# Attention and feed-forward layer on eight cores: key tiles taken from wide to narrow, the last head group finished by token halves, the first normalisation spread over tiles and engines, and two blocks made one

## The chip, the cores and the metric

One Trainium2 chip, eight NeuronCores, one program on all of them. The time is the device time of the slowest core in microseconds, for one execution of the whole layer.

## The reference

One transformer layer on 2048 tokens of 512 features: causal attention with 16 heads of 32 features, ternary weights and rotary positions, then a feed-forward of inner size 2048 with int8 weights, each followed by a residual and a layer norm.

```python
q, k, v = (split_heads(_bitlinear(x, w)) for w in (w_q, w_k, w_v))
q, k = _apply_rope(q, cos, sin), _apply_rope(k, cos, sin)
scores = jnp.einsum('bhqd,bhkd->bhqk', q, k) * scale
scores = jnp.where(causal[None, None], -jnp.inf, scores)
y = jnp.einsum('bhqk,bhkd->bhqd', jax.nn.softmax(scores, axis=-1), v)
x = _layernorm(x + _bitlinear(y, w_o), axis=-1)
gate = jax.nn.silu(_qmatmul(x, w_gate, s_gate))
x = _layernorm(x + _qmatmul(gate * _qmatmul(x, w_up, s_up), w_down, s_down), axis=-1)
```

`_bitlinear` multiplies by the weights rounded to -s, 0 or s, where s is the mean magnitude of 128 inputs.

## The kernel before

Core c owns the 256 queries c, c+8, c+16 and so on, so that all cores have the same share of the causal triangle. Each computes keys and values for all 2048 tokens. There are three blocks, and at the end of a block all engines meet. The order of the work on each engine is written out by hand, and semaphores join them.

**Projection** (`project_program`) makes queries, keys and values, and the maximum of each score row for the softmax. Keys and queries are split in two parts (`_hi`, `_lo`) for the precision of the product. Keys go to memory (`store_keys`) and come back in another layout (`load_keys`), in four blocks of 512 tokens, into six slots `k_slots`.

**Attention** (`attention_program`) works through G = 4 groups of four heads, each in NJ = 16 key tiles of 128 tokens: 64 steps, numbered e. Key tile j is seen by the queries from 16j on, that is by `width(j)` = 256 - 16j of them: 256 for tile 0, 16 for tile 15. TensorE computes the scores of the four heads for all 256 queries and adds a mask (L835, L840), ScalarE takes the exp of the seen part into one of PR = 4 buffers `probs` (L940), TensorE multiplies it by the values (L857), in the four column strips of its array, and VectorE adds it to `acc` (L961, L964), from which the softmax's denominators come. The scores have S3 = 3 pairs of banks. Steps go in pairs: scores of e+2 and e+3, then the values of e and e+1. The exp of step e waits for the add and the value step of e-4, since it overwrites their buffer; the scores of e wait for the exp of e-3.

The order of the tiles within a group is `ORDER`: 0, 1, 15, 2, 14, 3, ... 9, 8, so that a wide tile stands beside a narrow one and every later pair has 240 queries in sum. `BLOCKS`, `FIRST_USE`, `LAST_USE` and the order of the key loads follow from it.

After a group, `sums` (L866) multiplies `acc` by ones, VectorE inverts the sums in two halves (L977) and divides (L984), ScalarE and GpSimd split the result (L930, L806). This stands within the next group: the inversions at tiles 2 and 4, the division at 6, the split at 9 and 11. The output weights are quantised on the way, one quarter at each step of `SUM_AT`: magnitude and sign on ScalarE (L918, L922), mean on TensorE (L876), scale and mask on VectorE (L969, L971), product on GpSimd (L796), split on ScalarE (L926) and GpSimd (L801). Two copies of tail rows (`TAIL_AT`, L994) stand at tiles 2 and 4 of the first group. In the last group VectorE also casts the first gate and up quarters of feed-forward weights in four halves (`CAST_AT`, L1001) at tiles 5, 7, 9 and 11.

After the last exp TensorE adds the residual by a product with the identity (L901), computes the sums of the last group for all 256 queries, and the output projection: three products for each of four groups and two token tiles, 24 of 512 columns (L895). The products of the last group wait for `y_lo` of all 256 queries.

**Feed-forward** (`feed_forward_program`): VectorE takes the statistics of both token tiles (L1206 to L1212), GpSimd raises to the power -0.5 (L1099), VectorE normalises (L1216), TensorE turns (L1118), ScalarE and VectorE split (L1175, L1222). TensorE runs idle products meanwhile (12 and 5, L1125). Then 16 steps of gate, up and down (L1136, L1146), with casts of further weights on ScalarE (L1170) and VectorE (L1198); scaling, a second layer norm and the store end the program. The idle products and the casts use no result of the normalisation.

## Time and profile before

| what | us |
|---|---|
| median of three runs (lowest, highest) | 302.37 (301.42, 303.48) |
| the profiled execution | 301.62 |
| its span, slowest core | 299.7 |
| spans of the eight cores | 297.7 to 299.7 |
| TensorE busy in the span | 270.6 (90%) |
| VectorE, ScalarE, GpSimd busy | 215.1, 134.1, 116.4 |

The span runs from the first to the last instruction of a core; the execution's own time has some 2 us of start and end around it. Busy time is an average over the stages, which have different limits, so it doesn't tell what a stage waits for: for that the windows, the waits and the timeline are read.

### The profile page before, as it was taken

What the parts mean: (1) busy time and instruction counts of PE and PEld (TensorE: products, weight loads), DVE (VectorE), ACT (ScalarE), POOL (GpSimd) and SP (SyncE); (2) the same over time, 40 slices, a digit from 0 to 9 for tenths busy, and PEclk for the clock granted to TensorE, in tenths of its full rate; (3) what the DMA queues carried; (4) which work ended last, traced back from release to release, by engine and by line L of the source; (5) the groups of instructions that cost most, each with busy time, mean ns of one, the idle gap of its engine ahead of it and who ended that gap; (6) DMA issues with size and microseconds to landing.
All of it is one profiled execution on the core that took longest, in us unless ns stands there. A gap on an engine that the chain in (4) does not pass through costs nothing. (4 is left out here: it accounts for less than half of the span.)

```text
span 299.7 us, 5352 instructions; the slowest of 8 cores (297.7 to 299.7 us)
## 1 busy us (share of the span) xinstructions
PE 270.6 (90%) x2011; PEld 206.2 (69%) x2011; DVE 215.1 (72%) x330; ACT 134.1 (45%) x223; POOL 116.4 (39%) x109
## 2 busy tenths in 40 slices
PE   0789799989899999999989989999998999999980
PEld 0267577878567777776867767777674777999960
DVE  0499278969999899995546999999898554531125
ACT  1786384157220221254346755667653356233220
POOL 2369267599650059656000150321310014432223
PEclk9999999999999999999999999999999999999997
DMA  6964804277299932579979779999400000000001
GB/s 84 312 200 80 241 32 128 83 300 263 25 370 214 259 118 105 211 188 285 334 173 249 212 208 280 266 240 254 132 2 0 0 2 0 0 2 1 2 0 70
DMA packets 15001, 44.41 MB, mean 148 GB/s; under 512 B 1952, under 2 KB 2464, under 8 KB 13216
## 3 DMA queue, kind: packets, MB, share of 16 engines
q1 hardware_dynamic: 14976, 44.07, 51.9%
q8 instruction: 16, 0.26, 0.4%
q14 instruction: 9, 0.07, 0.1%
HBM read 29.38 MB, written 14.68 MB: 147 GB/s over the span
## 5 line engine op out<-in xcount | busy, mean ns | idle before, releaser
L940 ACT ACTIVATE at_probs<-ps 128x1024 f32<-128x1024 f32 (+7 forms) x64 | 39.0, 623 | 26.5 <-DVE at_acc L964 14.8
L964 DVE TENSOR_TENSOR at_acc<-at_probs,at_acc 128x960 f32<-128x960 f32 (+14 forms) x60 | 46.1, 769 | 4.8 <-DVE at_acc L964 0.5
L658 DVE TENSOR_TENSOR pj_run_max<-ps,pj_run_max 128x960 f32<-128x960 f32 (+14 forms) x60 | 39.8, 686 | 6.8 <-PE ps L446 6.2
L330 POOL TENSOR_TENSOR pj_rotated<-pj_rotated,pj_turned 128x512 f32<-128x512 f32 (+1 forms) x20 | 24.8, 1239 | 35.7 <-DVE pj_turned L646 35.6
L399 PE MATMUL ps<-wv_hi,xt_hi 128*128 128x512 f32 x64 | 29.9, 467 | 1.7 <-DVE wv_lo L615 1.7
L441 PE MATMUL ps<-pj_q_diag,pj_k_hi 128*128 128x256 f32 (+8 forms) x100 | 27.8, 345 | 2.1 <-DVE pj_run_max L654 1.2
L1236 DVE SCALAR_TENSOR_TENSOR v_all<-ps,s_gu,v_all 128x256 f32<-128x256 f32 x16 | 7.7, 484 | 30.1 <-PE ps L1136 28.5
L399 PE MATMUL ps<-xt_hi,wk_hi 128*128 128x512 f32 x64 | 28.2, 441 | 0.8 <-issue 0.8
L1106 POOL TENSOR_TENSOR ff_fuse_lo<-v_all,ff_fuse_hi 128x256 fp32r<-128x256 f32 x16 | 15.0, 936 | 35.0 <-ACT ff_fuse_hi L1190 35.0
L537 ACT ACTIVATE pj_k_hi<-pj_rotated 128x512 fp32r<-128x512 f32 x16 | 10.1, 633 | 39.0 <-POOL pj_rotated L330 39.0
L796 POOL TENSOR_TENSOR at_w_abs<-at_w_abs,at_w_sign 128x512 f32<-128x512 f32 x4 | 5.5, 1366 | 53.4 <-DVE at_w_abs L971 53.4
L399 PE MATMUL ps<-wv_lo,xt_hi 128*128 128x512 f32 x64 | 25.2, 393 | 0.0
L399 PE MATMUL ps<-xt_hi,wk_lo 128*128 128x512 f32 x64 | 25.1, 393 | 0.0
L314 POOL TENSOR_TENSOR v_all<-v_all,pj_run_max 128x512 f32<-128x512 f32 x12 | 16.8, 1397 | 21.5 <-DVE v_all L609 21.4
L399 PE MATMUL ps<-wv_hi,xt_lo 128*128 128x512 f32 x64 | 25.1, 391 | 0.0
L399 PE MATMUL ps<-xt_lo,wk_hi 128*128 128x512 f32 x64 | 25.0, 391 | 0.0
L441 PEld LDWEIGHTS ps<-pj_q_diag,pj_k_hi 128*128 128x128 f32 x100 | 18.4, 188 | 8.0 <-DVE pj_run_max L658 3.0
L384 PE MATMUL ps<-v_all,mean_of 128*128 128x512 f32 x24 | 14.2, 688 | 10.2 <-ACT v_all L501 10.2
L857 PE MATMUL ps<-at_probs,v_all 128*32 128x256 f32 (+15 forms) x512 | 22.4, 287 | 0.9 <-ACT at_probs L940 0.9
L525 ACT ACTIVATE v_all<-ps 128x512 f32<-128x512 f32 x16 | 9.3, 591 | 26.8 <-PE ps L399 26.7
L344 POOL TENSOR_TENSOR pj_k_lo<-pj_rotated,pj_k_hi 128x512 fp32r<-128x512 f32 x16 | 21.1, 1327 | 0.0
L399 PEld LDWEIGHTS ps<-wv_hi,xt_hi 128*128 128x128 f32 x64 | 12.1, 189 | 5.7 <-DVE wv_lo L615 3.5
(164 smaller groups left out, 656.7 us busy)
## 6 DMA issues: line engine op xcount, KB each, us to landing
parts<-pj_k_hi SPq DMA_DIRECT2D x32, 256.0 KB, 6.1
parts<-pj_k_lo SPq DMA_DIRECT2D x16, 256.0 KB, 5.9
xt_hi<-parts SPq DMA_DIRECT2D x5, 768.0 KB, 10.7
xt_lo<-parts SPq DMA_DIRECT2D x5, 768.0 KB, 13.5
v_all<-w_t SPq DMA_DIRECT2D x12, 256.0 KB, 8.7
x_raw<-x_t SPq DMA_DIRECT2D x6, 512.0 KB, 6.7
w_i<-w_ffn SPq DMA_DIRECT2D x4, 768.0 KB, 12.7
wk_hi<-parts SPq DMA_DIRECT2D x3, 768.0 KB, 12.6
```

Source lines behind the costliest of these rows:

```text
L314: nc.gpsimd.tensor_tensor(w_abs[:, n % 4, :], w_abs[:, n % 4, :], w_sign[:, n % 4, :], ALU.mult).then_inc(quant_done, 1)
L330: nc.gpsimd.tensor_tensor(rotated[:, u % 3, 0:w], rotated[:, u % 3, 0:w], turned[:, u % 2, 0:w], ALU.add).then_inc(rope_done, 1)
L344: nc.gpsimd.tensor_tensor(to, rotated[:, u % 3, 0:w], hi.bitcast(F32), ALU.subtract).then_inc(split_lo, 1)
L384: nc.tensor.matmul(ps[:, 4 + n % 4, :], mean_of[:], w_abs[:, n % 4, :], start=True, stop=True).then_inc(mean_ready, 1)
L399: last = nc.tensor.matmul(to, lhs, rhs, start=(k == 0 and n == 0), stop=(k == KC - 1 and n == 2))
L441: nc.tensor.matmul(to, keys, q_diag[:, n * heads:(n + 1) * heads, g, TQ - made:], start=True, stop=False)
L537: nc.scalar.activation(k_hi[:, (b % 2) * G + g, :], rotated[:, u % 3, :], ACT.Copy).then_inc(split_hi, 1)
L658: nc.vector.tensor_tensor(there, here, there, ALU.max).then_inc(max_taken, 1)
L857: last = nc.tensor.matmul(ps_y[rows, g % 2, 0, seen(e)], v_all[:, j, g * P + h * HD:g * P + (h + 1) * HD], probs[:, e % PR, h, seen(e)], s ...
L940: nc.scalar.activation(to, here[:, :, :, seen(e)], ACT.Exp, scale=SCALE).then_inc(exp_done, 1)
L964: nc.vector.tensor_tensor(a, p, a, ALU.add).then_inc(added, 1)
L1106: nc.gpsimd.tensor_tensor(fuse_lo[:, o % 2, :], fuse[:, o % 2, :], fuse_hi[:, o % 2, :].bitcast(F32), ALU.subtract).then_inc(fuse_lo_done, 1)
```

## The change

- `ORDER` is 0 to 15: widest tile first. The blocks of keys are loaded in order 0, 1, 2, 3, and the load of the block that is wanted third waits only for what it reads.
- `SUM_AT` and what follows it, the inversions and divisions move to the narrow half of a group (7, 8, 9; in the last group 5, 6, 7). ScalarE's split follows at 11, in the last group at 9.
- The four early casts go from VectorE to ScalarE, behind tiles 8, 10, 12, 14 of the last group.
- Tiles 8 to 15 are seen by none of the first 128 queries. In the last group the value steps of tiles 0 to 7 and of 8 to 15 therefore go to two banks, and the first 128 queries get their sums, inverse, division and split within the group (`divide_first`, `high_of_last`, `low_of_first`). Of the other 128 the early part is kept aside (`keep_early_half`) and the late one added at the end.
- The output projection goes by tokens: all of the first 128, then the second 128 in two halves of 256 columns, in three banks, each with its residual inside. 12 products of 512 columns and 24 of 256, where 24 of 512 were.
- The first token tile is normalised while the second is projected. The second tile's statistics are taken in halves and joined; VectorE normalises one half and ScalarE the other (`shift`, `x1_by_act`). Splits and turns go by these three parts, and the first gate product waits for two parts, its third key quarter for all.
- Both programs are one block. `x1t`, `fuse` and `rest` lie in buffers of attention that are free by then, and the feed-forward weights are placed in another order. The idle products are 8 and 1.
- The steps of the feed-forward from the first gate on are as before.

```diff
-ORDER = [0, 1] + [j for pair in zip(range(NJ - 1, NJ // 2, -1), range(2, NJ // 2 + 1)) for j in pair]
+ORDER = list(range(NJ))
...
-SUM_AT = {3: 0, 9: 1, NJ + 9: 2, 2 * NJ + 9: 3}
+SUM_AT = {5: 0, 11: 1, NJ + 12: 2, 2 * NJ + 12: 3}
...
-CAST_AT = {(G - 1) * NJ + 5 + 2 * n: n for n in range(4)}
+LAST = (G - 1) * NJ
+CAST_AT = {LAST + 8 + 2 * n: n for n in range(4)}
...
+        parts_of_o = [(0, slice(0, C)), (1, slice(0, C // 2)), (1, slice(C // 2, C))]
+        o_banks = [ps_all[:, n, 0:cols.stop - cols.start] for n, (_, cols) in enumerate(parts_of_o)]
...
+                    if e == LAST + NJ // 2:
+
+                        pe.wait_ge(y_done, G - 1)
...
+                    to, begin, end = g % 2, 0, NJ - 1
+                    if g == G - 1 and i < NJ // 2:
+                        end = NJ // 2 - 1
+                    elif g == G - 1:
+                        to, begin = G % 2, NJ // 2
...
+                    if pair == LAST + 8:
+
+                        sums(G - 1, (G - 1) % 2, first, pair)
...
                 pe.wait_ge(exp_done, NE)
+                pe.wait_ge(w_lo_done, KC)
+                pe.wait_ge(y_lo_done, G - 1)
+                out_products(0, 0)
+                pe.wait_ge(halves_added, 1)
+                sums(G - 1, (G - 1) % 2, second, NE)
+                out_products(0, 1)
+                out_products(0, 2)
                 pe.wait_ge(io_loaded, 16 * (w_ffn.shape[0] + 3))
-                for t in range(QT):
-                    nc.tensor.matmul(ps_o[:, t, :], ident[:], x_res[:, t, :], start=True, stop=False)
-                sums(G - 1)
...
+                residual(0)
                 pe.wait_ge(y_lo_done, G)
...
+                out_products(0, G - 1).then_inc(o_ready, 1)
+                for n in (1, 2):
+                    for k in range(G - 1):
+                        out_products(n, k)
+                    residual(n)
+                    pe.wait_ge(y_lo_last, 1)
+                    out_products(n, G - 1).then_inc(o_ready, 1)
+                turn(0)
+                pe.wait_ge(cast_by_act, len(CAST_AT))
+                idle_products(8)
+                turn(1)
+                turn(2)
+                idle_products(1)
...
+                act.wait_ge(rstd_done, QT)
+                act.wait_ge(shifted, 1)
+                nc.scalar.activation(x1[:, 1, parts_of_o[2][1]], o_banks[2], ACT.Identity, scale=rstd[:, 1:2],
+                                     bias=shift[:, 0:1]).then_inc(x1_by_act, 1)
+                high_tokens(1)
+                high_tokens(2)
...
+                statistics(0, o_banks[0], o_ready, 1)
+                moments(0, slice(0, 1))
+                variance(0)
+                normalise(0, x1[:, 0, :], o_banks[0], x1_by_dve)
+                statistics(1, o_banks[1], o_ready, 2)
+                statistics(2, o_banks[2], o_ready, 3)
+                moments(1, slice(1, 3))
+                variance(1)
+                low_tokens(0)
+                dve.wait_ge(rstd_done, QT)
...
+                normalise(1, x1[:, 1, parts_of_o[1][1]], o_banks[1], x1_by_dve)
+                low_tokens(1)
+                low_tokens(2)
```

VectorE at the end of the last group, before. `at_acc` is the sum of the exps, 128x4x112 means four heads of 112 queries; L977 inverts, L984 divides, L1009 is the split.

```order
L1001 CAST xt_lo<-w_i 128x1024
L964 TENSOR_TENSOR at_acc<-at_probs,at_acc 128x4x96
L964 TENSOR_TENSOR at_acc<-at_probs,at_acc 128x4x144
L964 TENSOR_TENSOR at_acc<-at_probs,at_acc 128x4x112
L964 TENSOR_TENSOR at_acc<-at_probs,at_acc 128x4x128
L977 RECIPROCAL at_inv<-ps 128x128 x2
L984 TENSOR_TENSOR at_y<-ps,at_inv 128x256
L1009 TENSOR_TENSOR q_lo<-at_y,q_hi 128x256
```

The same place after the change (L1227 inverts, L1233 and L1249 divide, L1239 and L1244 keep and add the halves of the second 128 queries):

```order
L1203 TENSOR_TENSOR at_acc<-at_probs,at_acc 128x4x96
L1227 RECIPROCAL at_inv<-ps 128x128
L1203 TENSOR_TENSOR at_acc<-at_probs,at_acc 128x4x80
L1233 TENSOR_TENSOR at_y<-ps,at_inv 128x128
L1203 TENSOR_TENSOR at_acc<-at_probs,at_acc 128x4x64
L1239 COPY at_y_early<-ps 128x128
L1203 TENSOR_TENSOR at_acc<-at_probs,at_acc 128x4x48
L1203 TENSOR_TENSOR at_acc<-at_probs,at_acc 128x4x32
L1203 TENSOR_TENSOR at_acc<-at_probs,at_acc 128x4x16
L1244 TENSOR_TENSOR at_y_early<-ps,at_y_early 128x128
L1227 RECIPROCAL at_inv<-ps 128x128
L1249 TENSOR_TENSOR at_y<-at_y_early,at_inv 128x128
```

The casts are gone from this row, one of two inversions and the first division moved in among the adds, and the last three adds are the narrowest.

ScalarE in the last tiles before:

```order
L940 ACTIVATE at_probs<-ps 128x4x96
L940 ACTIVATE at_probs<-ps 128x4x144
L940 ACTIVATE at_probs<-ps 128x4x112
L940 ACTIVATE at_probs<-ps 128x4x128
L930 ACTIVATE q_hi<-at_y 128x256
```

And after (`xt_hi` and `xt_lo` are the places of the cast weights, `q_hi` is where the result's high part lies):

```order
L1153 ACTIVATE at_probs<-ps 128x4x112
L1117 ACTIVATE q_hi<-at_y 128x256
L1153 ACTIVATE at_probs<-ps 128x4x96
L1133 ACTIVATE xt_hi<-w_i 128x1024
L1153 ACTIVATE at_probs<-ps 128x4x80
L1153 ACTIVATE at_probs<-ps 128x4x64
L1133 ACTIVATE xt_lo<-w_i 128x1024
L1153 ACTIVATE at_probs<-ps 128x4x48
L1153 ACTIVATE at_probs<-ps 128x4x32
L1133 ACTIVATE xt_lo<-w_i 128x1024
L1153 ACTIVATE at_probs<-ps 128x4x16
L1124 ACTIVATE q_hi<-at_y 128x128 x2
```

A cast of 1024 elements now stands between every second pair of exps.

TensorE from the last value steps to the projection, before (L857 values, L901 residual, L866 sums, L895 projection):

```order
L857 MATMUL ps<-at_probs,v_all 32x112 x4
L857 MATMUL ps<-at_probs,v_all 32x128 x4
L901 MATMUL ps<-x_res,ident 128x512 x2
L866 MATMUL ps<-at_acc,ones 32x256 x4
L895 MATMUL ps<-wv_hi,q_hi 128x512
L895 MATMUL ps<-wv_hi,q_lo 128x512
L895 MATMUL ps<-wv_lo,q_hi 128x512
```

After (L964 values, L1008 projection, L974 sums, L1014 residual):

```order
L964 MATMUL ps<-at_probs,v_all 32x16 x4
L1008 MATMUL ps<-wv_hi,q_hi 128x512
L1008 MATMUL ps<-wv_hi,q_lo 128x512
L1008 MATMUL ps<-wv_lo,q_hi 128x512
L974 MATMUL ps<-at_acc,ones 32x128 x4
L1008 MATMUL ps<-wv_hi,q_hi 128x512
L1008 MATMUL ps<-wv_hi,q_lo 128x512
L1008 MATMUL ps<-wv_lo,q_hi 128x512
L1008 MATMUL ps<-wv_hi,q_hi 128x512
L1008 MATMUL ps<-wv_hi,q_lo 128x512
L1008 MATMUL ps<-wv_lo,q_hi 128x512
L1014 MATMUL ps<-x_res,ident 128x512
```

The sums cover half the queries and come behind the first three projection products, and the residual stands inside the projection.

## Rows read from the trace of the kernel before

**Rows 1.** Windows: stretch, its length, then busy time and count of each engine.

```profile
194.30:211.50 17.20, 17.07 (x233) 12.38 (x232) 16.10 (x21) 11.36 (x20) 4.47 (x3) 1.00 1.03 249
...
228.40:237.70 9.30, 8.65 (x44) 5.42 (x44) 5.00 (x8) 0.42 (x1) 0.00 (x0) 1.00 0.00 0
237.70:243.50 5.80, 5.35 (x25) 3.85 (x25) 4.84 (x10) 4.49 (x5) 1.21 (x3) 1.00 0.00 0
243.50:299.70 56.20, 46.58 (x320) 42.50 (x320) 20.45 (x34) 17.68 (x34) 17.79 (x19) 0.96 0.03 10
```

**Rows 2.** Waits in 157 to 229 us: total, times, longest.

```profile
ACT at_probs L940 <- DVE at_acc L964: 14.8, 20, 1.5
```

**Rows 3.** Groups by shape in 157 to 229 us: busy us, mean ns, idle before.

```profile
L977 DVE RECIPROCAL at_inv<-ps 128x128 f32<-128x128 f32 x6 | 5.7, 951 | 0.0
...
L964 DVE TENSOR_TENSOR at_acc<-at_probs,at_acc 128x640 f32<-128x640 f32 x4 | 6.0, 1497 | 0.4
L964 DVE TENSOR_TENSOR at_acc<-at_probs,at_acc 128x960 f32<-128x960 f32 x4 | 4.6, 1158 | 0.5 <-ACT at_probs L940 0.2
L964 DVE TENSOR_TENSOR at_acc<-at_probs,at_acc 128x64 f32<-128x64 f32 x4 | 0.9, 225 | 0.4
L940 ACT ACTIVATE at_probs<-ps 128x1024 f32<-128x1024 f32 x4 | 4.1, 1026 | 3.8 <-PE ps L840 2.4 <-DVE at_acc L964 1.4
L940 ACT ACTIVATE at_probs<-ps 128x64 f32<-128x64 f32 x4 | 0.9, 220 | 0.0
```

**Rows 4.** Timeline of TensorE, group boundary and two balanced pairs: start, us, instruction.

```profile
196.14 1.24 PE L857 MATMUL ps<-at_probs,v_all 128*32 128x256 f32 x16
197.20 0.61 PE L866 MATMUL ps<-at_acc,ones 128*32 128x256 f32 x8
197.74 0.74 PE L835 MATMUL ps<-q_stack,wk_lo 100*128 100x256 f32 x4
...
216.99 0.65 PE L857 MATMUL ps<-at_probs,v_all 128*32 128x16 f32 x16
217.57 0.74 PE L835 MATMUL ps<-q_stack,xt_lo 100*128 100x256 f32 x4
...
219.47 0.74 PE L835 MATMUL ps<-q_stack,xt_lo 100*128 100x256 f32 x4
```

**Rows 5.** Timeline, end of group 0: scores of tile 18, exp of 16, scores of 19.

```profile
176.51 0.74 PE L835 MATMUL ps<-q_stack,xt_lo 100*128 100x256 f32 x4
177.05 1.02 ACT L940 ACTIVATE at_probs<-ps 128x1024 f32<-128x1024 f32 x1 [0.95 <-DVE at_acc L964]
...
178.13 0.74 PE L835 MATMUL ps<-q_stack,xt_hi 100*128 100x256 f32 x4 [0.83 <-ACT at_probs L940]
```

**Rows 6.** Timeline from the last exp to the last projection product.

```profile
227.75 0.60 ACT L940 ACTIVATE at_probs<-ps 128x512 f32<-128x512 f32 x1 [0.39 <-DVE at_acc L964]
228.16 2.94 DVE L964 TENSOR_TENSOR at_acc<-at_probs,at_acc 128x384 f32<-128x384 f32 x4
...
228.76 1.98 PE L901 MATMUL ps<-x_res,ident 128*128 128x512 f32 x4
...
231.15 0.64 PE L866 MATMUL ps<-at_acc,ones 128*32 128x256 f32 x8 [0.41 <-DVE at_acc L964]
...
231.72 0.50 PE L895 MATMUL ps<-wv_hi,q_hi 128*128 128x512 f32 x1
...
237.07 0.39 PE L895 MATMUL ps<-wv_lo,q_hi 128*128 128x512 f32 x1
```

**Rows 7.** Timeline of the first normalisation, to the first gate product.

```profile
237.76 0.70 DVE L1206 BATCH_NORM_STATS2 ff_stats<-ps 128x6 f32<-128x512 f32 x1 [2.76 <-PEq L773]
...
239.12 1.90 ACT L1170 ACTIVATE ff_rest<-w_i 128x2048 fp32r<-128x2048 int8 x1
...
239.79 1.57 DVE L1216 TENSOR_SCALAR v_all<-ps,ff_mean_var,ff_rstd 128x512 f32<-128x512 f32 x2
...
240.64 1.42 PE L1118 MATMUL ps<-ident,v_all 128*128 128x128 f32 x8
...
243.57 0.36 PE L1136 MATMUL ps<-ff_x1t_hi,xt_hi 128*128 128x256 f32 x1 [0.35 <-DVE ff_x1t_lo L1222]
```

484 lines of the change are left out of this document (257 added, 227 removed).

## The prediction, made before the changed kernel was run

> **What bounds the kernel now.** The windows over the stages came first [rows 1]. Attention ends at 228.4 us, the output projection at 237.7, the first normalisation at 243.5, the feed-forward at 299.7. In a middle attention group TensorE is busy 17.07 of 17.20 us and VectorE 16.10: TensorE sets the pace, and VectorE has about 1 us to spare. The feed-forward's 56.2 us and the projections ahead of attention run instructions that the change leaves alone. What can move is attention and the 15 us between its last exp and the first gate product.
>
> The groups by shape [rows 3] give what a key tile costs each engine. An exp takes 1.026 us on 1024 elements and 0.220 on 64, so about 0.6 on 512. An add takes 1.158 us on 960 and 0.225 on 64; on 640 the line between these gives 0.83, but the row has 1.497. I read that as the mark of a GpSimd subtraction beside it: such a neighbour costs 0.65.
>
> The timeline of TensorE [rows 4] gives the period of a pair of tiles (two score steps, two value steps). A balanced pair starts its scores at 217.57 and the next at 219.47: 1.90 us. The value steps of such a pair (widths 16 and 224) take 0.58, from 216.99 to 217.57; I use 0.55, since the step of width 16 seems to cost 0.03 over the line. Widths 256 and 240 take 1.06 (196.14 to 197.20), the sums behind them 0.54 (to 197.74). So a value step costs 0.04 us + 1.95 ns per query, and the rest of a pair 1.35. Seven balanced pairs and the wide one make 7 x 1.90 + 2.40 = 15.7 us. With 0.54 for the sums and about 1.0 for the product on magnitudes (what is left of 17.2) this is a whole group: TensorE doesn't wait in a middle group.
>
> Where it waits: at the end of group 0 the exp of tile 16 waited 0.95 us for an add, and the scores of tile 19 came 1.62 us after those of 18, where two score steps stand 0.65 apart [rows 5]. ScalarE waited 14.8 us for adds in all [rows 2]; nearly all of it costs TensorE nothing. At the end of attention it costs: the last exp ends at 228.35, VectorE works on four late adds until 231.10, and at 231.15 the last sums start [rows 6]. Then TensorE issues 24 projection products, the first at 231.72, the last at 237.07 (0.23 each), then the blocks change, and the first gate product starts at 243.57 [rows 6, 7]. From last exp to first gate: 15.22 us.
>
> **The order of tiles.** TensorE's work is linear in width, so the periods become 2.40, 2.27, 2.15, 2.02, 1.90, 1.78, 1.65 and 1.53, and still sum to 15.7. What changes is who fits into a pair. VectorE needs 2.1 us for widths 224 and 208 against 2.27, and 0.5 for 32 and 16 against 1.53: it barely keeps up in the wide half and recovers in the narrow one. With four buffers of exps it can be some three tiles late before TensorE notices. In group 0 two tail copies (1.2 each, an estimate from the longest add) and scale-and-mask (1.4, twice the 0.70 of a 512-wide statistics row [rows 7]) stand at tiles 2 to 5. Adding up the adds, with 0.6 for one neighbour, tile 6's ends 13.3 us after the first scores; the exp behind it ends at 13.9, and the scores that want it could start at 13.6: 0.3 lost. At the group's end only adds of 0.3 are left, so the wait there (0.97, and 0.2 ahead of it) goes: net -0.9. Groups 1 and 2: reciprocals and division now stand at tiles 7 to 9 and scale-and-mask at 12, where VectorE has its slack; they stay at 17.2 each. No row has two narrow value steps together. I take the 0.03 per group that width 16 showed. The other end: if none of the four narrowest steps costs less than half a balanced pair's 0.55, that is 0.6 per group, 2.5 in all. Less than the line is excluded to within 0.1, since the eight weight loads remain.
>
> The Trainium skill (TensorE: Matmul & The Clock Gate, "Wait — 56ns, not 53.3ns?") says that matmuls never start closer than about 25 ns, however small they are. By that page, eight products of a narrow step take an estimated 0.2 us, the four narrowest lose 0.33 per group against the line, and attention 1.3. The row speaks against it: width 16 with 224 showed 0.03 [rows 4], not 0.13.
>
> **The last group.** Four casts go from VectorE to ScalarE behind tiles 8, 10, 12 and 14. One costs 1.03: half of the 1.90 for 2048 [rows 7], with a fixed part. Eight exps (3.2), four casts (4.1) and two splits (0.7) make 8.0 us there, where TensorE needs 6.7: ScalarE will end last. It also waits behind tile 9 for the division of group 2. VectorE reaches that about 12.5 us after the group's first scores (adds of tiles 0 to 7, two reciprocals of 0.95 [rows 3], a neighbour); the value step of tile 8 wants it at 12.2 too. Adding up from there, the last exp ends 18.0 us after the first scores, where TensorE alone would allow 16.7; the ends are 17.3 (no neighbour, no wait) and 18.8 (two neighbours). In before those scores come 0.95 later than they will now and the last exp at 228.35; it will be at 227.8: **-0.55** for attention (ends -1.3 and +0.3; +2.8 if narrow steps are dear).
>
> **From last exp to first gate**, counted from that exp's end. The last adds are 0.2 to 0.3 and VectorE has no backlog, so nothing stands for the 2.8 us until 231.15.
> TensorE: last values until 0.15; 12 full products at 0.23, half the sums 0.36, the residual 0.9 (half of 1.98 [rows 6]); first tokens ready at 4.3. Two half banks: 24 products of half width at 0.12, residual 0.9: 7.9, result at 8.05. The residual, hidden in the wait until now, comes onto the path with 1.8 us; that is in the sum.
> VectorE meanwhile: add the halves 0.3, reciprocal 0.95 behind the sums (from 1.45), divide and split 0.3 each, to 3.4, long before TensorE wants it (5.7). For 128-wide steps I take 0.3, between 0.22, the smallest exp, and half a reciprocal.
> First tokens: statistics began 2.03 before the normalisation, with the second tile's among it [rows 7]; 4.4 + 1.9 + 0.8 = 7.1, all beside TensorE. Second tokens: statistics of the last half from 8.1, 0.4; mean and variance 0.35; power on GpSimd 0.7: 9.6. But VectorE has the low part of the first tokens queued ahead of the rest: turned at 8.6 (0.7 for four turns [rows 7]), high part 9.2, low part 10.0. Shift 0.15, the two halves side by side on VectorE and ScalarE 0.4: 10.6. Turn 0.4, high 0.4, low 0.5: first gate at 12.0. ScalarE's cast (1.90) and table load lie between 3.4 and 6.7, hidden. The idle products fill TensorE to 10.4. The ends: 11.4 if the parts overlap as well as in before, 13.5 if each handoff is 0.2 dearer. Against 15.22 this is **-3.2** (ends -3.8 and -1.7).
>
> **Sum.** -0.55 - 3.2 = -3.8. The feed-forward stays at 56.2. The profiled execution took 301.62 (span 299.7); it becomes 297.8 (span 295.9). The median of the runs is 302.37, 0.75 above, so the forecast in its terms is 302.37 - 3.8 = 298.6. About 1% (3.0 us) is what a measurement of this kernel can tell from no change.
>
> **Rivals.**
> B, narrow steps or ScalarE's end are dear. For it: ScalarE is over-full by 1.3 us in the last eight tiles, and the rule on matmul starts. Against: the 0.58. It gives back 1.3 to 1.8: 300.2, within 1%.
> C, the tail is a chain of short handoffs, and mine are too cheap. The change adds some nine between engines after the projection; at 0.2 more each the gate comes at 13.8: time 300.4. For it: 0.35 us of idling before the first gate product [rows 7]. Against: half of these steps run beside TensorE's.
> D, the wide half becomes VectorE's: **slower**. Adds of tiles 0 to 7 take 7.9, two neighbours 1.3, a reciprocal 0.95: 10.1 against TensorE's 9.4; in group 0 the tail copies and scale-and-mask make it 12.8 against 9.9. If the backlog were not absorbed, this would cost 3 x 0.7 + 2.9 = 5.0: time 303.6. It decides from a backlog of three tiles; I count two at most. It is slower than now from 3.8 lost.
> E, both parts come out at their good ends, -1.3 and -3.8: 297.3. For it: in the last group VectorE works for nobody on the path once the casts are gone.
>
> The Trainium skill (GPSIMD Engine Reference, "1. Specifications") says that GpSimd shares its SBUF interfaces with VectorE and contends with VectorE instructions that have two SBUF inputs. The 1.497 agrees [rows 3]. By it D gains weight: the weights' subtractions on GpSimd now fall on tiles 3 and 4 of a group, where adds are wide.
>
> **Chances.** Forecast 0.55, E 0.10, B 0.15, C 0.12, D 0.08. Faster by over 1% means under 299.35. Forecast and E are that, B and C within 1%: faster 0.65, same 0.27, slower 0.08. The range runs from E less the spread of the runs (half of 303.48 - 301.42), 296.2, to C with the same above it and some of D, 301.8.
>
> **What would show it.** Right: the exp of tile 16 doesn't wait for an add; groups of 17.2 us; the last exp ends 18 us after its group's first scores, and ScalarE has no gap before it; sums within 1.5 us of the last exp; the gate 12 us behind it; the feed-forward at 56.2. Wrong: ScalarE waits for adds at tiles 6 to 12 with TensorE idle (D); pairs of widths 32 and 16 last over 1.6 (B); over 13 us from last exp to gate (C); TensorE's granted clock leaves 1.00 before the first gate product.

## The result: 1% slower, where 1.3% faster was forecast

| | kernel before | changed kernel |
|---|---|---|
| median of the runs on one chip, us | 302.73 | 304.43 |
| ratio of the times, 95% interval | | 1.0097 (1.0073 to 1.0122) |
| profiled execution, us | 301.62 | 303.91 |
| slowest span of its cores, us | 299.7 | 302.1 |

The medians are of all 13 executions of each kernel and the ratio is of the undisturbed ones alone, since the chip at times runs any kernel in a slower state; so the two don't give the same quotient.

The view of the cores, changed kernel (span of each, mean granted clock of TensorE):

```profile
core 0: 301.5 us, clock 0.974
...
core 2: 300.9 us, clock 0.988
core 3: 296.8 us, clock 0.984
...
core 5: 302.1 us, clock 0.969
core 6: 295.3 us, clock 0.990
...
```

Cores 1, 4 and 7 have spans of 301.0 to 301.7 us at a clock of 0.974 to 0.975.

Before, the eight cores lay within 2 us of each other. Now core 6 has 295.3 and the slowest has 302.1. That core 6 comes near the forecast span (295.9) is luck: its first exp started at 154.8 us, where that of the slowest core before, core 3, started at 158.2; from there to the end core 6 gained 0.9 us, not 3.8. These starts lie up to 3.4 us apart in the changed kernel; what is left of the difference between the cores goes with the clock and with waits for loads. So the table cuts the execution at marks that every core has: the start of the first exp of each group (the one of 1024 columns), the end of the last exp, and the first gate product, all read from the timelines of ScalarE and TensorE.

| us | group 0 | 1 | 2 | 3 | last exp to gate | sum |
|---|---|---|---|---|---|---|
| before, core 3 | 18.82 | 17.26 | 17.25 | 16.79 | 15.22 | 85.34 |
| after, core 6 (clock never low here) | 18.07 | 18.50 | 17.78 | 17.88 | 12.24 | 84.47 |
| after, core 5 (slowest) | 18.07 | 20.03 | 17.09 | 20.08 | 13.79 | 89.06 |

In the windows of core 6, in the columns of [rows 1], the feed-forward is what it was, and the stretch from last exp to gate has lost 3 us:

```profile
227.01:239.25 12.24, 11.53 (x76) 8.95 (x76) 6.88 (x19) 5.62 (x9) 1.61 (x3) 1.00 0.00 0
239.25:295.30 56.05, 46.62 (x320) 42.53 (x320) 20.64 (x35) 17.67 (x34) 17.79 (x19) 0.95 0.03 10
```

Two things are to be explained: the groups, 2.1 us longer in sum on an undisturbed core (72.23 against 70.12), and the cores that fall behind that one, by up to 4.6 us from the first exp to the first gate product (89.06 against 84.47).

**The groups.** The waits of ScalarE within attention, core 6 (total, times, longest; [rows 2] is the same view of before):

```profile
ACT at_probs L1153 <- DVE at_acc L1203: 6.6, 13, 1.0
ACT q_hi L1117 <- DVE at_y L1223: 5.9, 3, 2.3
```

The wait for adds fell from 14.8 us to 6.6. In its place ScalarE's split of the group before (L1117) waits for the division (L1223) in each of three groups; before, that split had waited 0.4 us once. The timeline of group 1 on core 6 (ScalarE, then VectorE, then TensorE):

```profile
184.81 0.43 ACT L1153 ACTIVATE at_probs<-ps 128x320 f32<-128x320 f32 x1
...
187.77 0.42 ACT L1117 ACTIVATE q_hi<-at_y 128x256 fp32r<-128x256 f32 x1 [2.00 <-DVE at_y L1223]
...
176.42 8.23 DVE L1203 TENSOR_TENSOR at_acc<-at_probs,at_acc 128x960 f32<-128x960 f32 x7
184.57 0.95 DVE L1216 RECIPROCAL at_inv<-ps 128x128 f32<-128x128 f32 x1
185.44 0.63 DVE L1203 TENSOR_TENSOR at_acc<-at_probs,at_acc 128x512 f32<-128x512 f32 x1
185.98 0.94 DVE L1216 RECIPROCAL at_inv<-ps 128x128 f32<-128x128 f32 x1
...
187.32 0.41 DVE L1223 TENSOR_TENSOR at_y<-ps,at_inv 128x256 f32<-128x256 f32 x1
...
188.51 0.74 PE L934 MATMUL ps<-q_stack,xt_lo 100*128 100x256 f32 x4 [1.34 <-ACT at_probs L1153]
```

ScalarE starts the exp of tile 11 (320 columns) at 184.81, just behind VectorE's add of tile 7: the ring of four buffers is full (tiles 8, 9 and 10 have their exps and wait for their adds), so that ScalarE is four tiles ahead. What stands behind tile 11 in ScalarE's order then waits for what stands behind tile 9 in VectorE's: two reciprocals, two adds, the division, 2.9 us. TensorE gets no exps meanwhile and idles 1.34 us.

In the last group the same happens on core 6 at tile 9, and TensorE's own wait for the division ahead of its value step of tile 8 comes on top:

```profile
212.33 6.45 DVE L1203 TENSOR_TENSOR at_acc<-at_probs,at_acc 128x960 f32<-128x960 f32 x5
...
221.71 0.41 DVE L1223 TENSOR_TENSOR at_y<-ps,at_inv 128x256 f32<-128x256 f32 x1
...
208.30 0.74 PE L934 MATMUL ps<-q_stack,xt_hi 100*128 100x256 f32 x4
...
220.20 0.22 PE L939 MATMUL ps<-mask,ident 128*128 128x32 bf16 x2
222.27 0.62 PE L964 MATMUL ps<-at_probs,v_all 128*32 128x128 f32 x16 [1.86 <-DVE at_y L1223]
```

TensorE is ready 12.1 us after the group's first scores (208.30); the division ends 13.8 us after them. From taking up tile 0 to the end of the division VectorE needed 10.6 us; what made the division late is where it began. ScalarE and VectorE on core 6:

```profile
209.13 3.60 ACT L1153 ACTIVATE at_probs<-ps 128x1024 f32<-128x1024 f32 x4 [1.68 <-PE ps L939]
...
211.54 0.69 DVE L1200 COPY at_acc<-at_probs 128x1024 f32<-128x1024 f32 x1
```

The first exp (1.03 us) is done at 210.15, and VectorE takes it up 1.39 us later, since it is still at the scaling of weights and the adds of group 2. How long the last group is goes with this lateness: on core 2, where waits for keys had held up group 2, it is 0.28 us and the last group takes 16.76 us; in experiment 5 below it is 2.14 and the group takes 18.52, and on the two cores there that waited for keys 1.38 and 17.82.

**The cores.** Six of the eight cores have a stretch of low clock at this last wait. Core 0, timeline of TensorE:

```profile
224.79 1.02 PE L964 MATMUL ps<-at_probs,v_all 128*32 128x128 f32 x16 [1.77 <-DVE at_y L1223]
226.17 1.22 PE L934 MATMUL ps<-q_stack,wk_lo 100*128 100x256 f32 x4
227.31 1.20 PE L934 MATMUL ps<-q_stack,wk_lo 100*128 100x256 f32 x4
```

and the window of the low stretch (the granted clock is the number ahead of the last two):

```profile
224.50:235.00 10.50, 10.21 (x109) 7.98 (x110) 5.81 (x14) 5.16 (x11) 1.19 (x2) 0.51 0.01 2
```

The granted clock is 0.51, so 1.2 GHz for 2.4: two score steps stand 1.14 us apart where they stood 0.65 apart. The last group becomes 20.21 us (17.88 on core 6), the stretch to the gate 13.48 (12.24): 3.6 us for this core. Cores 1, 4, 5 and 7 show the same (3.6 to 3.8 us); core 3 a shorter stretch; core 5 also has one behind the 1.34 us of group 1. Core 2 has none, though TensorE waited there for keys three times in group 2 (1.16, 1.67 and 1.03 us), which made that group 21.1 us. That a core escapes is luck; that all eight do is rare, and the slowest sets the time.

**The neighbours.** The groups by shape, core 5, same columns as [rows 3]:

```profile
L1203 DVE TENSOR_TENSOR at_acc<-at_probs,at_acc 128x896 f32<-128x896 f32 x4 | 6.2, 1540 | 0.4
L1203 DVE TENSOR_TENSOR at_acc<-at_probs,at_acc 128x832 f32<-128x832 f32 x4 | 5.0, 1250 | 0.3
L1203 DVE TENSOR_TENSOR at_acc<-at_probs,at_acc 128x640 f32<-128x640 f32 x4 | 3.2, 806 | 0.2
L1203 DVE TENSOR_TENSOR at_acc<-at_probs,at_acc 128x128 f32<-128x128 f32 x3 | 3.6, 1201 | 0.3
```

640 columns are back on the line (1497 before, 806 now), and 896, 832 and 128 have left it. Such a mean hides what one neighbour costs, since only some of its adds have one. Before the change, core 3, the add of 640 columns in the stretch from 208 to 209.5 us (a GpSimd product of 512 columns runs beside it) and the one from 226.5 to 228 (nothing beside it); then the one of 896 columns from 216.5 to 218 after the change, core 5, with a GpSimd subtraction beside it:

```profile
L964 DVE TENSOR_TENSOR at_acc<-at_probs,at_acc 128x640 f32<-128x640 f32 x1 | 1.7, 1722 | 0.1
L964 DVE TENSOR_TENSOR at_acc<-at_probs,at_acc 128x640 f32<-128x640 f32 x1 | 0.8, 825 | 0.1
L1203 DVE TENSOR_TENSOR at_acc<-at_probs,at_acc 128x896 f32<-128x896 f32 x1 | 2.0, 1992 | 0.1
```

The price is 0.9 us at 640 columns, 0.9 at 896 (1092 ns without) and 0.9 at 128 (293 ns without, 1190 to 1208 with). The whole line, from the list of costliest groups:

```profile
L1203 DVE TENSOR_TENSOR at_acc<-at_probs,at_acc 128x960 f32<-128x960 f32 (+14 forms) x60 | 49.7, 828 | 6.9 <-ACT at_probs L1153 2.9
```

For the kernel before this row has 46.1 us for the same 60 adds. The lowest mean of each shape in these traces, taken as the time without a neighbour, sums to 10.2 us a group, 40.8 in all; by this estimate GpSimd's eleven instructions in attention cost VectorE's adds 5.3 us before and 8.9 now. Eight of them have 512 columns and three have 256.

### The profile page after: what moved, and what is told of

Same layout as the page of the kernel before. It is cut to its first block and busy times, and to the rows that moved or that the text cites. A ratio compares the mean times of both kernels' runs of the same rounds, so it can differ in the third digit from the quotient of the medians.

```text
span 302.1 us, 5383 instructions; the slowest of 8 cores (295.3 to 302.1 us)
## 1 busy us (share of the span) xinstructions
PE 274.5 (91%) x2025; PEld 213.0 (71%) x2025; DVE 213.6 (71%) x332; ACT 137.7 (46%) x230; POOL 114.9 (38%) x110
## 5 line engine op out<-in xcount | busy, mean ns | idle before, releaser
L1203 DVE TENSOR_TENSOR at_acc<-at_probs,at_acc 128x960 f32<-128x960 f32 (+14 forms) x60 | 49.7, 828 | 6.9 <-ACT at_probs L1153 2.9
L1153 ACT ACTIVATE at_probs<-ps 128x1024 f32<-128x1024 f32 (+7 forms) x64 | 38.0, 623 | 24.0 <-PE ps L939 14.8
L910 POOL TENSOR_TENSOR wv_lo<-v_all,wv_lo 128x256 fp32r<-128x256 f32 x16 | 15.0, 936 | 34.2 <-ACT wv_lo L1187 34.2
L964 PE MATMUL ps<-at_probs,v_all 128*32 128x256 f32 (+15 forms) x512 | 22.4, 297 | 1.9 <-DVE at_y L1223 1.9
L386 PE MATMUL ps<-v_all,mean_of 128*128 128x512 f32 x24 | 15.0, 733 | 8.8 <-ACT v_all L503 8.8
L346 POOL TENSOR_TENSOR pj_k_lo<-pj_rotated,pj_k_hi 128x512 fp32r<-128x512 f32 x16 | 21.1, 1321 | 0.0
L964 PEld LDWEIGHTS ps<-at_probs,v_all 128*32 128x32 f32 x512 | 11.9, 115 | 8.3 <-issue 3.4
L401 PEld LDWEIGHTS ps<-wv_hi,xt_hi 128*128 128x128 f32 x64 | 12.1, 189 | 5.2 <-DVE wv_lo L617 3.0
## 6 DMA issues: line engine op xcount, KB each, us to landing
xt_lo<-parts SPq DMA_DIRECT2D x5, 768.0 KB, 12.2
wk_lo<-parts SPq DMA_DIRECT2D x3, 768.0 KB, 12.2
```

What stands on the lines that cost most here:

```text
L346: nc.gpsimd.tensor_tensor(to, rotated[:, u % 3, 0:w], hi.bitcast(F32), ALU.subtract).then_inc(split_lo, 1)
L401: last = nc.tensor.matmul(to, lhs, rhs, start=(k == 0 and n == 0), stop=(k == KC - 1 and n == 2))
L910: nc.gpsimd.tensor_tensor(fuse_lo[:, o % 2, :], fuse[:, o % 2, :], fuse_hi[:, o % 2, :].bitcast(F32), ALU.subtract).then_inc(fuse_lo_done, 1)
L964: last = nc.tensor.matmul(ps_y[rows, to, 0, seen(e)], v_all[:, j, g * P + h * HD:g * P + (h + 1) * HD], probs[:, e % PR, h, seen(e)], star ...
L1153: nc.scalar.activation(to, here[:, :, :, seen(e)], ACT.Exp, scale=SCALE).then_inc(exp_done, 1)
L1203: nc.vector.tensor_tensor(a, p, a, ALU.add).then_inc(added, 1)
```

## The experiments

Three theories. W: VectorE's lateness makes ScalarE and TensorE wait for a division, and the clock falls behind TensorE's idle stretch. N: narrow tiles by themselves let the clock fall. R: the ring of four buffers of exps binds by itself, wherever the waits stand.

**1. The order alone.**

```diff
 (kernel before)
-ORDER = [0, 1] + [j for pair in zip(range(NJ - 1, NJ // 2, -1), range(2, NJ // 2 + 1)) for j in pair]
+ORDER = list(range(NJ))
```

> The kernel before with one line changed: key tiles go 0 to 15; inversions, divisions, casts and block boundary stay. Theory W (VectorE's backlog from wide tiles in a row makes ScalarE and TensorE wait for a division; the clock falls only behind such a wait): group 0 is 18.1 us instead of 18.8; in groups 1 and 2 the division stands at tile 6, the split on ScalarE at tile 9, with two adds and a reciprocal less ahead of it than in the changed kernel, so they last 17.3 to 17.8; the last group, with the casts on VectorE at tiles 5 to 11, is later than 16.8, but the wait of 2.8 us for the last adds goes; granted clock 1.00 until the end of the projection on cores whose TensorE waits under 1 us at a time. Time within 1% of before. Theory N (narrow tiles in a row leave TensorE too little work, and the clock falls whatever the waits): the clock is at its lower level in the narrow half of some group on most cores, though no wait of 1.5 us stands there; time over 1% slower than before.

Measured: 306.52 us, ratio 1.0164 (1.0102 to 1.0226): over the 1% that W allowed. Group 0 took 20.12 us on every core where 18.1 was expected, group 1 took 18.3 to 25.5 in the low clock, groups 2 and 3 took 17.15 and 16.63. The timeline of TensorE at the end of group 0, core 0:

```profile
174.77 0.26 PE L857 MATMUL ps<-at_probs,v_all 128*32 128x16 f32 x8 [0.43 <-ACT at_probs L940]
...
176.98 1.22 PE L835 MATMUL ps<-q_stack,xt_hi 100*128 100x256 f32 x4 [1.23 <-ACT at_probs L940]
```

and its windows before and behind:

```profile
160.00:174.00 14.00, 13.86 (x172) 9.93 (x172) 13.32 (x16) 7.55 (x15) 3.28 (x3) 1.00 1.01 260
...
180.00:190.00 10.00, 10.00 (x75) 6.85 (x68) 7.25 (x9) 3.52 (x6) 0.00 (x0) 0.50 1.03 246
```

VectorE went late (its tail copies and the scaling of weights still stood where the old order had room for them), two short waits followed, and the clock fell on all eight cores, for 3 to 20 us. In groups 2 and 3 the same narrow tiles ran at full clock, so narrow tiles alone don't lower it.

This run shows more than that. Its groups 2 and 3 have the new order with the old places: inversions at tiles 2 and 4, division at 6, ScalarE's split at 9, scaling of weights at 10. VectorE takes up the first exp of groups 2 and 3 only 0.03 and 0.32 us late (1.02 and 1.39 in the changed kernel), its 60 adds sum to 46.5 us (49.7), and the two groups take 17.15 and 16.63 us, where the changed kernel takes 17.78 and 17.88. So outside group 0 it isn't the order that costs: it is where the change has put the other work. The new order with the old places in groups 1 to 3 and the new tail was not tried.

**2. ScalarE's split two tiles later.**

```diff
-                    if g and i == (9 if e >= LAST else 11):
+                    if g and i == (9 if e >= LAST else 13):
```

> The changed kernel, with ScalarE's split of a finished group at tile 13 instead of 11 in groups 1 and 2 (the last group as it is). Theory W: the wait of 2.0 us on ScalarE for the division and the 1.3 us on TensorE behind it go; group 1 falls from 18.5 to 17.3 to 17.6 us, group 2 from 17.8 to 17.3 to 17.5, no core has a lower clock there; the last group and the tail stay (20.3 and 13.5 where the clock falls). Time 1.0 to 1.7 us under the changed kernel's, so 0.4 to 0.7% closer to before. If the ring of four buffers is the bound (rival R), group 1 stays over 18.2.

Measured: ratio 1.0035 (0.9989 to 1.0080). Groups 1 and 2 take 17.22 and 17.25 us on every core, with no low clock in them. What ScalarE still waits for the division on core 6 is the last group's wait alone:

```profile
ACT q_hi L1117 <- DVE at_y L1223: 2.3, 1, 2.3
```

The ring has its four buffers as before, so R as stated falls; VectorE does the same work, so it was the place of one waiting instruction in ScalarE's order. (A ring of more buffers wasn't tried.) TensorE's wait in the last group is 2.2 to 2.3 us now and the clock falls behind it on all eight cores: part of what was won in groups 1 and 2 is lost there, since VectorE is as far behind as it was.

**3. The division of the last group two tiles earlier.**

```diff
-                    start = 5 if e >= LAST else 7
+                    start = 3 if e >= LAST else 7
```

> The changed kernel, with the inversions of the last group at tiles 3 and 4 and the division at 5 (instead of 5, 6, 7). VectorE has the same work, but the division comes two adds (about 1.5 us) sooner. Theory W: TensorE's value step of tile 8 waits under 0.5 us instead of 1.8; the last group lasts 16.8 to 17.6 us on every core, the clock stays at 1.00 through projection and normalisation, tail 12.3; time 3 to 5 us under the changed kernel's and 1% under before. Theory N: the last group keeps its narrow tiles and the clock still falls on most cores: group 19 to 20, tail 13.5, time less than 2 us under the changed kernel's.

Measured: ratio 1.0073 (1.0040 to 1.0105). W's forecast of 1% under the kernel before missed. In the profile the last group takes 17.63 us and the stretch to the gate 12.24 on six cores. But the wait moved to the sums of the first queries, and there the clock fell on two cores, 0 and 7 (on cores 3 and 7 it also fell behind group 1's wait). Core 0:

```profile
224.13 0.43 PE L974 MATMUL ps<-at_acc,ones 128*32 128x128 f32 x8 [1.32 <-DVE at_acc L1203]
```

A wait that is taken away in one place turns up at VectorE's next delivery: the lateness is VectorE's, and where it shows is a matter of order. The spans show how little six good cores help:

```profile
core 6: 294.2 us, clock 0.992
core 7: 301.0 us, clock 0.964
```

**4. Products that fill the wait.** Eight products of 128 columns, whose result nobody reads, ahead of the wait in the last group. The wait stays.

```diff
                     if e == LAST + NJ // 2:
-
+                        for _ in range(8):
+                            nc.tensor.matmul(ps_y[:, (G - 1) % 2, 1, second], mean_of[:], ident[:], start=True, stop=True)
                         pe.wait_ge(y_done, G - 1)
```

> The changed kernel, with eight products of 128 columns (f32, into columns of a bank that nobody reads until the end) ahead of TensorE's wait for the division in the last group. They fill the 1.8 us of waiting and change nothing else. Theory W, clock by the idle stretch: the clock stays at 1.00 on all cores, the last group lasts 17.9 us as on the one core where it held, tail 12.3, time 3 to 4 us under the changed kernel's. Theory N: the clock falls as before, time as the changed kernel's within 0.5%.

Measured: ratio 1.0029 (0.9998 to 1.0060); in the last group and behind it the clock never falls on any core: 17.82 and 12.24 us on all eight. Core 0:

```profile
219.99 2.03 PE L952 MATMUL ps<-ident,mean_of 128*128 128x128 f32 x16
221.95 0.62 PE L965 MATMUL ps<-at_probs,v_all 128*32 128x128 f32 x16
```

The filler stands exactly where the idling stood, and the value step comes no earlier. All that is won is the clock. The ratio is 0.7% lower than the changed kernel's, some 2 us, where 3 to 4 were expected. That the time is no better comes from group 1: its wait of 1.34 us is untouched, and behind it three cores of the profile fell.

**5. Both mends.** Experiments 2 and 4 in one kernel.

> The changed kernel with both mended waits: ScalarE's split of group g-1 stands at tile 13 of groups 1 and 2 instead of 11, and eight products of 128 columns run on TensorE ahead of its wait for group 2's division in the last group. W (VectorE's backlog makes TensorE wait for a division, and the granted clock falls behind that wait): no wait over 1 us on TensorE in groups 0 to 2, so no fall of the clock on any core; group lengths 18.1, 17.2, 17.25, 17.8, tail 12.25 on all eight cores; that is 18.82+17.25+17.25+16.79+15.21 = 85.3 us before against 82.6 now, spans of 294 to 295.5, ratio about 0.990 (0.987 to 0.994), time about 299.5 beside 302.5 of the kernel before. N (narrow tiles alone let the clock fall): some cores still show 1.2 GHz in the narrow half of a group and lose 1 to 3 us there; ratio 0.998 to 1.005. R (the ring of four buffers of exps binds): the gap returns elsewhere, as a group of 18.5 or more with TensorE waiting for exps; ratio above 0.998.

Measured: 299.34 us beside 300.89, ratio 0.9916 (0.9881 to 0.9951). Groups 18.07, 17.22, 17.26, tail 12.24, as W said, but the last group 18.52 on five cores, where 17.8 was expected: without the waits of groups 1 and 2, in which it could catch up, VectorE enters this group 2.14 us late. And two cores lost over 4 us in group 2 to something else, a wait for a load of keys, with the clock low behind it. Core 5, timeline of TensorE:

```profile
206.07 1.11 PE L934 MATMUL ps<-q_stack,xt_lo 100*128 100x256 f32 x4 [1.69 <-DMA xt_lo<-parts]
```

and the window behind it:

```profile
206.50:212.00 5.50, 5.50 (x41) 4.67 (x40) 2.05 (x5) 1.52 (x5) 0.73 (x1) 0.50 0.98 214
```

**6. GpSimd's weight splits moved to narrow tiles.**

```diff
-ABS_AT, SIGN_AT, QUANT_AT, HIGH_AT, LOW_AT = ({e + later: n for e, n in SUM_AT.items()}
-                                              for later in (-2, -1, 1, 7, 8))
+ABS_AT, SIGN_AT, QUANT_AT = ({e + later: n for e, n in SUM_AT.items()} for later in (-2, -1, 1))
+HIGH_AT = {12: 0, NJ + 8: 1, 2 * NJ + 8: 2, 3 * NJ + 11: 3}
+LOW_AT = {13: 0, NJ + 9: 1, 2 * NJ + 9: 2, 3 * NJ + 12: 3}
```

> The changed kernel with the two splits of each quarter of the output weights moved from tiles 3 and 4 of a group to tiles 8 and 9 (12 and 13, where they stand now, in group 0 for quarter 0; 11 and 12 in the last group), so that GpSimd's subtraction no longer runs beside adds of 832 and 896 columns. W with a dear neighbour (the subtraction costs the adds beside it about 1.3 us per group): division of group g-1 comes 1.0 to 1.3 us earlier in each group; ScalarE's wait for it in group 1 falls from 2.0 us to under 1.0, TensorE's 1.3 us there to nothing, group 1 goes from 18.5 to 17.3; in the last group TensorE's wait of 1.8 us falls to 0.5 to 0.8 and most cores keep the clock at 1.00; last group 17.5, ratio 0.993 to 1.000. W with a cheap neighbour (0.65, as I had predicted): the waits shrink by 0.6 us only, to 0.7 and 1.2; some cores still fall; ratio 1.000 to 1.006. N or R: group lengths as in the changed kernel within 0.3 us, ratio 1.007 to 1.012.

Measured: ratio 1.0048 (1.0015 to 1.0080). A split verdict. In the last group it is as W with a dear neighbour said: TensorE's wait is 0.94 us (1.86), the group 17.4, and no core's clock falls there. In group 1 nothing changed, 18.51 with the same 1.34 us, and behind it the clock fell on three cores; that part of W is wrong. The adds by shape, core 1:

```profile
L1204 DVE TENSOR_TENSOR at_acc<-at_probs,at_acc 128x896 f32<-128x896 f32 x4 | 4.4, 1092 | 0.4
...
L1204 DVE TENSOR_TENSOR at_acc<-at_probs,at_acc 128x576 f32<-128x576 f32 x4 | 4.8, 1193 | 0.3
```

and TensorE's two waits in the timeline:

```profile
190.34 0.74 PE L935 MATMUL ps<-q_stack,xt_lo 100*128 100x256 f32 x4 [1.34 <-ACT at_probs L1154]
...
222.58 0.62 PE L965 MATMUL ps<-at_probs,v_all 128*32 128x128 f32 x16 [0.94 <-DVE at_y L1224]
```

What 896 and 832 (1025 ns) save (4 x 0.45 and 4 x 0.23, 2.7 us) comes back in part at 576 (966 ns before the edit, 1193 now) and 320: the 60 adds of this core sum to 48.9 us, 0.8 under the changed kernel's 49.7. Group 1's wait doesn't hang on how late VectorE is by a microsecond, since the ring is full at tile 11 either way; it hangs on the places of split and division, as experiment 2 shows.

**7. The old order in groups 0 to 2, the new one in the last.** With the filler; the placement tables of the kernel before in groups 0 to 2.

```diff
+PAIRED = [0, 1] + [j for pair in zip(range(NJ - 1, NJ // 2, -1), range(2, NJ // 2 + 1)) for j in pair]
+ORDERS = [PAIRED] * (G - 1) + [list(range(NJ))]
...
-SUM_AT = {5: 0, 11: 1, NJ + 12: 2, 2 * NJ + 12: 3}
+SUM_AT = {3: 0, 9: 1, NJ + 9: 2, 2 * NJ + 9: 3}
...
+                    starts = (5, 6, 7) if e >= LAST else (2, 4, 6)
```

> The old paired order of tiles, with its places for inversions, divisions, weights and splits, in groups 0 to 2; wide to narrow only in the last group, with everything behind it as in the changed kernel, and the eight filler products of 128 columns ahead of TensorE's wait there. W: groups 0 to 2 as before (18.82, 17.25, 17.25), last group 17.6 to 18.0 with the clock at 1.00, tail 12.25; against the kernel before +1.0 - 2.95 = -1.9 us, ratio 0.9935 (0.990 to 0.997). If the new order in groups 0 to 2 were worth its 0.75 us in group 0 only, the kernel with both waits mended beats this one by 0.75 us. N: last group 19 or more on some cores with the clock low, ratio 0.998 to 1.005. R: last group as in the changed kernel, 19 to 20, from exps that wait for adds.

Measured: 299.15 us beside 300.89, ratio 0.9935 (0.9906 to 0.9965). Groups 18.85, 17.25, 17.25, last 18.37 (0.4 over what was expected), tail 12.24, no low clock on any core. The adds sum to 46.5 us. Most of what the change was seen to give is in this kernel, and it has the old order in three groups of four.

**8. The kernel before, held for as long.** TensorE's value step of step 8 of the last group waits for three fills on GpSimd.

```diff
+                    if e == (G - 1) * NJ + 7:
+                        pool.wait_ge(scores_ready, (G - 1) * NJ + 10)
+                        pool.wait_ge(w_lo_done, KC)
+                        for n in range(3):
+                            if n:
+                                pool.wait_ge(held, n)
+                            nc.gpsimd.memset(w_sign[:], 0.0).then_inc(held, 1)
...
+                    if e == (G - 1) * NJ + 8:
+                        pe.wait_ge(held, 3)
```

> The kernel before, with its paired order, and one wait put in by hand: in the last group TensorE's value step of step 8 waits for three fills of 1024 columns on GpSimd (about 3.1 us, 1.3 of them beside score steps), so TensorE idles about 1.8 us as it does in the changed kernel. W (it is the idle stretch that lets the clock fall, whatever tiles stand around it): the clock falls to 1.2 GHz for about 10 us on most cores, the last group goes from 16.8 to 20 to 21 us, the profile is 3 to 5 us longer than that of the kernel before. N (the narrow tiles let it fall): the clock stays at 1.00 and only the 1.8 us are lost, the last group is 18.6.

Measured, in one execution: 304.63 us beside 300.89. The clock fell on all eight cores; the last group took 19.3 to 20.3 us and the stretch to the gate 15.1 to 16.4. Core 1, timeline of TensorE:

```profile
221.42 1.03 PE L867 MATMUL ps<-at_probs,v_all 128*32 128x64 f32 x16 [1.71 <-POOL at_w_sign L824]
222.38 1.22 PE L843 MATMUL ps<-q_stack,wk_lo 100*128 100x256 f32 x4
```

and the window behind the wait:

```profile
221.50:231.50 10.00, 10.00 (x90) 7.19 (x91) 7.05 (x11) 2.44 (x5) 0.90 (x1) 0.50 0.01 2
```

It is one execution, but all eight cores agree, and with experiment 4 it settles it between W and N: one wait of 1.7 us among balanced pairs does what the change did. On core 1 it costs 3.5 us in the group and 1.1 behind it, 4.6 for 1.7 of waiting.

**9. Three mends.** Experiments 2, 4 and 6 in one kernel.

> Three mends together: ScalarE's split of the group before at tile 13 in groups 1 and 2, the weights' splits of quarters 1 to 3 at tiles 8 and 9 (11 and 12 in the last group), and the eight filler products in the last group. W: no wait over 1 us in any group, groups 18.07, 17.2, 17.0 to 17.2, 17.4, tail 12.24, in sum 82.0 against 85.3 of the kernel before; spans of 293.5 to 296 but for cores that wait for a load of keys; 0.5 to 1.0 us under the kernel with the split and the filler alone; ratio 0.985 to 0.991. If the neighbour's cost doesn't matter any more once the split stands at 13: same as that kernel, ratio 0.991. R or N: some group over 18 or the clock low without a wait before it.

Measured: 298.53 us beside 301.09, ratio 0.9928 (0.9895 to 0.9962). Groups 18.07, 17.22, 17.26, last 18.17, tail 12.24: 0.35 us under experiment 5, not the 0.5 to 1.0 expected, and the last group isn't 17.4. In experiment 6, where groups 1 and 2 still had ScalarE's waits, VectorE entered the last group 1.38 us late; here it is 2.14 again. That isn't the whole difference: core 3 of this profile entered with 1.38 and took 17.82.

**10. And the loads of residual and scales later.**

```diff
-                    elif n == w_ffn.shape[0]:
+                    elif n == w_ffn.shape[0] + 4:
...
-                    elif n == w_ffn.shape[0] + 1:
+                    elif n == w_ffn.shape[0] + 5:
```

> As the kernel with the three mends, and the loads of the residual rows and of the scales issued with the two last key blocks, four key loads later than now, so that less is under way while the keys of groups 2 and 3 are fetched. If the waits for keys (1.5 and 1.7 us on cores 4 and 5 of the kernel with split and filler, with a fall of the clock behind each and 3.7 to 4 us more of that core's span) come from these loads beside them: no wait for keys on any core, all spans within 296, ratio 0.002 to 0.006 lower than without the change, about 0.984. If they come from the other cores' traffic or from the key loads themselves: one or two cores still wait over 1 us and the ratio stays within 0.003 of the kernel with the three mends.

Measured: 298.21 us beside 301.09, ratio 0.9912 (0.9886 to 0.9938), the lowest time of all. The profile has no wait of 1 us for keys and no low clock, but neither has the profile of experiment 9, and the two ratios can't be told apart. What makes a load late is open.

**11. Experiment 7 with the last weight splits at tiles 11 and 12.**

```diff
+HIGH_AT = {**{e: n for e, n in HIGH_AT.items() if n < 3}, 3 * NJ + 11: 3}
+LOW_AT = {**{e: n for e, n in LOW_AT.items() if n < 3}, 3 * NJ + 12: 3}
```

> The paired order in groups 0 to 2 and wide to narrow in the last, with the filler, and the last quarter's two weight splits moved from tiles 0 and 1 of the last group to 11 and 12. W: the last group falls from 18.4 to 17.4, as it did with the wide-to-narrow order everywhere (18.5 to 17.4); groups 18.84, 17.25, 17.25, tail 12.24: 83.1 in sum, 2.2 under the kernel before, ratio 0.990 (0.987 to 0.993); 1.0 us over the kernel with the three mends, if what the new order gives in groups 0 to 2 (0.75 + 0.0 + 0.2) survives in the slowest of eight cores. If loads of keys hold some core in the new order and not in this one, the two come out alike. If GpSimd's neighbour is not what makes the last group long: last group 18.4 still, ratio 0.9935.

Measured: ratio 0.9973 (0.9927 to 1.0020), above the 0.987 to 0.993 that was expected, and inconclusive in time. In the profile the last group is 17.54 us on five cores (18.37 without the edit) and 17.9 to 18.1 on the others, tail 12.24. VectorE enters it 1.51 us late on seven cores, where it was 2.35 in experiment 7.

**All runs together.** Every compared execution lists the mean granted clock of each core. Under 0.98 it was, counted by core: 3 of 160 for the kernel before (5 of 184 on the other chip), 51 of 88 for the changed kernel, 51 of 64 in experiment 2, 23 of 64 in 3, 10 of 64 in 4, 12 of 64 in 6, 2 of 56 in 5, none of 80 in 7; 13 of 32 in experiment 1, all 8 in experiment 8, 2 of 40 each in 9 and 10, none of 32 in 11 (the kernel before beside these last: 2 of 72). This mean misses short falls: in the profile of experiment 1 the clock fell on all eight cores and three are under 0.98. With eight cores and the slowest counting, 10 of 64 is still seven executions of eight in which some core fell.

## Why the prediction was wrong, point by point

- **Group 0, -0.9.** Right, a little too much: -0.75, and the exp of tile 16 doesn't wait for an add.
- **Narrow steps.** Right. On core 6 two steps of widths 32 and 16 are followed by the next scores after 0.25 us, where the line with my 0.03 gives 0.20:

```profile
209.65 0.32 PE L964 MATMUL ps<-at_probs,v_all 128*32 128x32 f32 x16
209.90 0.39 PE L934 MATMUL ps<-q_stack,xt_hi 100*128 100x256 f32 x1
```

  The Trainium skill (TensorE: Matmul & The Clock Gate, "Wait — 56ns, not 53.3ns?") would have 16 products of any width take an estimated 0.4 us; here they take 0.25, in four column strips, so this trace doesn't follow that rule.
- **"Groups 1 and 2 ... stay at 17.2 each."** This is the step that failed first: 18.50 and 17.78. I asked whether VectorE would be so late that adds hold up exps, and found two tiles of backlog at most where three would decide. The backlog was there, at least three tiles at tile 7, but it needn't hold up an exp to cost: ScalarE had a division to wait for only two tiles back. [Rows 2] already showed that the ring is often full (20 of the 64 exps waited for an add), so that ScalarE often runs four tiles ahead of VectorE. I had read that row as harmless. The slack that the sentence gives VectorE in the narrow half wasn't there either: with inversions and division at 7 to 9 and the scaling at 12 it came 1.75, 1.02 and 1.39 us late into groups 1, 2 and 3, while experiment 1, with the same order and the old places, was 0.03 to 0.32 late and had groups of 17.15 and 16.63.
- **"Such a neighbour costs 0.65."** It costs 0.9. The row's 1.497 is a mean of four adds, three at 1.72 with a neighbour and one at 0.83 without, and I took the mean's excess for the price. The neighbour was also not a subtraction but, for the most part, the product on GpSimd (L796). I counted one neighbour in group 0 and one or two in the last, and none in the narrow half, where an add of 128 columns took four times its time. Summed over the adds, the eleven instructions cost 8.9 us after the change and 5.3 before, since before the change not every one of them had an add start while it ran. The Trainium skill (GPSIMD Engine Reference, "1. Specifications") says that GpSimd contends for shared interfaces with VectorE instructions that have two SBUF inputs, as these adds have; these rows agree.
- **The last group, -0.55.** The last exp came 18.7 us after the first scores on core 6, not 18.0, within my ends. The wait was foreseen as division at 12.5 against 12.2; it was 13.8 against 12.1, and all of the 1.3 us is the lateness with which VectorE entered the group (1.39), for which my sum has no term. I priced 0.3 us of waiting at 0.3 us. The -0.55 itself doesn't follow from its terms. Before, these first scores stood at

```profile
210.32 0.74 PE L835 MATMUL ps<-q_stack,xt_hi 100*128 100x256 f32 x4
```

  that is 18.03 us ahead of the last exp's end (228.35), so 0.95 earlier and 18.0 long gives -0.98. Attention as a whole, from its first exp to the end of its last, became 2.1 us longer on core 6.
- **From last exp to first gate, 12.0.** Right: 12.24 where the clock is up. The twelve full products, the halves, the hidden cast and the order of handoffs came as worked out: statistics of the first tokens 4.7 us behind the last exp, the last projection product at 8.1 (predicted 4.4 and 8.05). The feed-forward: 56.05 against 56.2.
- **The clock.** Listed among the signs, priced nowhere. It costs a core up to 3.8 us at the last wait and 1.5 more behind group 1's (of which 0.7 comes back in group 2), and each of the eleven compared executions of the changed kernel has at least two cores under 0.98. On the slowest core it is larger than either term of my sum.
- **The rivals.** D had the right first half: the wide half becomes VectorE's, and the kernel is slower. Its mechanism was half right: ScalarE's waits for adds fell from 14.8 to 6.6 us, and the waits that stop TensorE are for a division. Of B, narrow steps play no part, but ScalarE's end plays a small one: from 222.16 us on ScalarE works through the split, six exps and three casts without a gap, and TensorE waits for the last exp:

```profile
227.06 0.26 PE L964 MATMUL ps<-at_probs,v_all 128*32 128x16 f32 x8 [0.41 <-ACT at_probs L1153]
```

  In experiment 6 it is 0.79. Whether the casts cost more than this in the last group wasn't tried. C and E play none.

In figures, against the kernel before and on core 6: -0.75 +1.24 +0.53 +1.09 -2.98 = -0.87 us, where -3.8 was forecast: the tail's term was right (-2.98 against -3.2), attention's had the wrong sign (+2.11 against -0.55). From core 6 to the slowest, core 5, another 4.6 by the table; -0.87 + 4.6 = +3.7, beside 2.4 between the two slowest spans, since core 5 also began its attention earlier than core 3 had. The 0.97% of the ratio are 2.9 us.

The mended kernels say what the parts are worth: the last stretch -3.0 us; the order 0.75 in group 0; and the last group +0.6 (experiment 6) to +1.7 (experiment 5), which no experiment with the new last group won back wholly.
